# A graph network kernel: five chunks of edge numbers loaded ahead, and the packing's selections narrower and shared with ScalarE

## The chip, the cores and the metric

One NeuronCore of a Trainium2 chip runs the whole program. The metric is the device time of one execution in microseconds; lower is better. In these texts PE is TensorE, DVE is VectorE, ACT is ScalarE, POOL is GpSimd and SP is SyncE. ACTq and SPq are the parts of ACT and SP that issue transfers.

## The reference

There are 100,000 nodes with 32 features and 50,000 edges sorted by their destination. Three layers of message passing come first, with a normalisation:

```python
for _ in range(3):
    summed = segment_sum(x[src], dst, num_segments=N)   # N = 100000
    x = summed / max(count_of_dst, 1)
    final = final + x * 0.25
x = layernorm(x0 + final)
```

Then two small networks of two matrix products each run on every edge (on `x[dst]`, `x[src]` and 16 edge values), their results are summed by `dst` and by `src`, a third network runs on every node's two sums, and `layernorm(x + result)` is the output. That part is the same before and after the change apart from a few semaphores.

Only a node that receives an edge has a value other than zero after a layer, so in layers two and three only edges whose source itself receives an edge matter ("active" edges).

## The kernel before, in words

The edges are cut into NCH = 98 chunks of 512, each as U = 4 tiles of 128 edges, one edge to a lane: TILES = 392 tiles. `front()` does the three layers.

**The gathers.** For the first layer POOL issues one indirect gather for each tile (L429, 392 of them, 128 rows of 128 bytes each), into `ring`, which has room for 65 chunks. It starts when DVE has made `get[SRC]`, the source numbers turned so that each edge has its lane (L493). That comes from `nat`, the numbers loaded row by row by SP (L896, L898), padded (L901), made float by DVE (L477) and transposed by PE (L819). Gather n waits until gather n-8 (in chunks) has landed.

**The front of DVE.** While POOL gathers, DVE works through the index arithmetic in one long order: the padded numbers are written to DRAM (L905) and read back with their neighbours (`near`, L911 to L913), which L506 waits for. Runs of equal destinations are found, then selections of lanes are made and multiplied on PE to mark active nodes (L586) and to look them up (L643). ACT meanwhile issues nineteen transfers of weights (L1001), the last of them `b2nn`, which reads the same 32 floats for every one of 128 lanes and 16 repeats, 2,048 pieces of 128 bytes.

**The packing.** Each chunk's active edges are packed into CW = 2 tiles of 128. `slot` holds, for each edge, its place among the chunk's active edges (0 to 255), or -1. For each of the four tiles of a chunk DVE compares the numbers 0 to 255 (`steps`, f16) with the lane's slot and writes a 128x256 selection in bf16 into `pick[c % 2]` (L674):

```python
for u in range(U):
    ins = v.tensor_scalar(pick[h][:, u, :], steps[:, 0:CW * P], slot[...], None, ALU.is_equal)
ins.then_inc(pick_ready, 1)
```

PE multiplies each half of a selection with the edge's six values (`vals`) and sums over the four tiles (L870, 8 matmuls a chunk). DVE may write `pick` for chunk c only when PE has done chunk c-2 (`packed_ready`). ACT has no work in this stretch.

**The layers.** After the packing and some arithmetic DVE starts layer one: for each chunk one selection of lanes (L726), one product (L728), which waits for that chunk's gather, and four additions into `node_sums` (L746); ACT makes the other selections (L1042, L1047), PE the products (L888). When all sums are there SP stores them (L967), and POOL begins layer two's gathers (L446) when all those stores have landed. The chunk order is written out by hand everywhere; there is no planner.

Of the kernel before, what the change touches and what calls it, by code (L numbers as in the profile page):

```python
# [5 lines left out]
ALU = mybir.AluOpType  # L6
ACT = mybir.ActivationFunctionType
F32 = mybir.dt.float32
I32 = mybir.dt.int32
# [79 lines left out]
def gnn(nc, x, src, dst, edge_attr, W1f, b1f, W2f, b2f, W1b, b1b, W2b, b2b, W1n, b1n, W2n, b2n, out):  # L89
# [70 lines left out]
    with ExitStack() as ctx:  # L160
# [71 lines left out]
        def front():  # L232


            with ExitStack() as lctx:
                def tmp(name, shape, dt=F32):
                    return lctx.enter_context(nc.sbuf_tensor(name, shape, dt))
# [46 lines left out]
                off_lane, src_hot = [carve([P, CE], BF16, 2) for _ in range(2)], [carve([P, CE], BF16, 2) for _ in range(HOTS)]  # L284
                lane_p = carve([P, 1])
                lower, ones16, zeros16 = carve([P, P], BF16, 2), carve([P, P], BF16, 2), carve([P, P], BF16, 2)
# [8 lines left out]
                pick = [carve([P, U, CW * P], BF16, 2) for _ in range(2)]  # L295
                packed = carve([P, CTILES, V])
                assert taken[0] <= nat_words

                into = tmp("into", [P, TILES, WB])
                into_c = tmp("into_c", [P, CTILES, WC])  # L300
# [16 lines left out]
                def fsem(name):  # L317
# [8 lines left out]
                     "place_ready", "get_ready"))  # L326
                (dst_hot_ready, dst_hot_too, dst_off, marked, table_ready, off_ready, src_hot_ready, src_hot_too, looked, chosen_ready, act_ready, ranked,
                 vals_ready, pick_ready, packed_ready, rel_row_ready, rel_spread, list_ready, lanes_off) = (
                     fsem(n) for n in (
                         "dst_hot_ready", "dst_hot_too", "dst_off", "marked", "table_ready", "off_ready",  # L330
                         "src_hot_ready", "src_hot_too", "looked",
                         "chosen_ready", "act_ready", "ranked", "vals_ready", "pick_ready", "packed_ready",
                         "rel_row_ready", "rel_spread", "list_ready", "lanes_off"))
                slot_ready = fsem("slot_ready")
                kept = [fsem(f"kept{q}") for q in range(GATHERS)]
# [47 lines left out]
                def shared_under(c):  # L383
                    return max(c, 0) // 4
# [4 lines left out]
                with nc.Block() as block:  # L389
                    @block.gpsimd  # L390
                    def _(pool):
# [60 lines left out]
                    def _(dve):  # L452
# [361 lines left out]
                    def _(pe):  # L814
# [50 lines left out]
                        for c in range(NCH):  # L865
                            pe.wait_ge(pick_ready, c + 1)
                            for j in range(CW):
                                b, t = divmod(c * CW + j, PACK)
                                for u in range(U):
                                    ins = nc.tensor.matmul(bank[4 + b][:, t * V:(t + 1) * V],  # L870
                                                           pick[c % 2][:, u, j * P:(j + 1) * P], vals[:, c * U + u, :],
                                                           start=(u == 0), stop=(u == U - 1))
                            ins.then_inc(packed_ready, 1)
# [113 lines left out]
                    @block.scalar  # L987
                    def _(act):
                        act.wait_ge(emptied, 6)

# [14 lines left out]
                        for c in range(NCH):  # L1005
                            if not shared(c):
                                continue
                            hold(act, dst_hot_too, shared_under(c))
                            for u in range(U):
                                ins = nc.scalar.activation(off[:, u, :], lane_no[:, :], ACT.Square,  # L1010
                                                           bias=lane_at[:, c * U + u:c * U + u + 1], scale=2.0)
                            ins.then_inc(dst_off, 1)
                            act.wait_ge(dst_off, shared_under(c) + 1)
                            hold(act, marked, c - HOTS + 1)
                            nc.scalar.activation(dst_hot[c % HOTS], off[:, :, :], ACT.Relu, bias=one[:, 0:1],
                                                 scale=-1.0).then_inc(dst_hot_too, 1)
                        k = 0
                        for c in range(NCH):
                            if shared(c):
# [15 lines left out]
                        def lane_hots(n):  # L1035
# [8 lines left out]
                            ins.then_inc(lanes_off, 1)  # L1044
                            act.wait_ge(lanes_off, n + 1)
                            hold(act, summed, n - 1)
# [551 lines left out]
        def edges_fast():  # L1598


            with ExitStack() as lctx:
# [3 lines left out]
                def pair(name, shape, dt=F32):  # L1605
# [29 lines left out]
                    for n in ("rows_in", "attrs_in", "scattered", "at_in", "y_in"))  # L1635
# [3 lines left out]
                    "z0_ready", "sq0_ready", "var0_ready", "rs0_ready", "y0_ready", "source_chain"))  # L1639
                unpack_ready, s_hi_ready, s_rest_ready, s_mid_ready, s_lo_ready, rows_cleared = (sem(f"h_{n}") for n in (  # L1640
                    "unpack_ready", "s_hi_ready", "s_rest_ready", "s_mid_ready", "s_lo_ready", "rows_cleared"))
                (put_ready, same_ready, pick_ready, picked, placed, turned, turned_out, hid_mm, hid_ready,
                 flow_mm, y_lo_ready, summed, sums_ready, ech, hot_ready, hi_ready, rest_ready, mid_ready, lo_ready,
                 windowed, added, set_up, rank_ready, weight_ready, y_hi_ready, y_rest_ready, y_mid_ready) = (
                     sem(f"h_{n}") for n in (
                         "put_ready", "same_ready", "pick_ready", "picked", "placed", "turned",
                         "turned_out", "hid_mm", "hid_ready", "flow_mm", "y_lo_ready", "summed", "sums_ready", "chain",
                         "hot_ready", "hi_ready", "rest_ready", "mid_ready", "lo_ready", "windowed", "added", "set_up",
                         "rank_ready", "weight_ready", "y_hi_ready", "y_rest_ready", "y_mid_ready"))
                attr_main = edge_attr[0:(NCH - 1) * CE, :].rearrange("(c u p) d -> c p u d", p=P, u=U)  # L1650
# [11 lines left out]
                with nc.Block() as block:  # L1662
# [251 lines left out]
                    def _(pe):  # L1914
# [78 lines left out]
                    def _(act):  # L1993
# [75 lines left out]

                        act.wait_ge(rank_ready, 1)  # L2070
                        nc.scalar.activation(weight[:, :], rank[:, :], ACT.Exp).then_inc(weight_ready, 1)
                        for h in range(2):
                            nc.scalar.copy(bank[h][2 * D:3 * D, :], zeros[2 * D:3 * D, 0:CE]).then_inc(rows_cleared, 1)
                        square0(0)
# [292 lines left out]
```

## Time and profile before

| | us |
|---|---|
| three runs | 2520.51, 2525.89, 2528.72 (median 2525.89) |
| the profiled execution | 2521.53 |
| its span, first to last instruction | 2519.3 |
| DVE busy | 2047.7 (81%) |
| PE busy | 1740.0 (69%) |
| POOL busy | 1747.0 (69%) |
| ACT busy | 1210.6 (48%) |

The rows further down give busy time as the union of an engine's instructions, and "mean ns" or "took" as one instruction's own duration; instructions of one engine overlap, so the pace (start to start) is shorter than the duration. "Idle before it" is the time the engine stood still ahead of an instruction, with what released it. In DMA rows a share of 6.25% is one of the sixteen DMA engines busy all the time.

### The profile page before, as it was taken

What the parts mean: (1) busy time and instruction counts of PE and PEld (TensorE: products, weight loads), DVE (VectorE), ACT (ScalarE), POOL (GpSimd) and SP (SyncE); (2) the same over time, 40 slices, a digit from 0 to 9 for tenths busy, and PEclk for the clock granted to TensorE, in tenths of its full rate; (3) what the DMA queues carried; (4) which work ended last, traced back from release to release, by engine and by line L of the source; (5) the groups of instructions that cost most, each with busy time, mean ns of one, the idle gap of its engine ahead of it and who ended that gap; (6) DMA issues with size and microseconds to landing.
All of it is one profiled execution on the core that took longest, in us unless ns stands there. A gap on an engine that the chain in (4) does not pass through costs nothing. (4 is left out here: it accounts for less than half of the span.)

```text
span 2519.3 us, 61817 instructions
## 1 busy us (share of the span) xinstructions
PE 1740.0 (69%) x18555; PEld 1198.7 (48%) x18555; DVE 2047.7 (81%) x6323; ACT 1210.6 (48%) x2923; POOL 1747.0 (69%) x1492
## 2 busy tenths in 40 slices
PE   0234457765666566664888888888898788748886
PEld 0223346653333333332565555555565555536664
DVE  3998988885666688887898888888888888838887
ACT  0877047773444455554444444444444444325664
POOL 5877777766777676552688888888888888853331
PEclk9999997776666655555888888888888987869998
DMA  2045124446999533333555555555555555447775
GB/s 51 14 105 144 30 63 144 136 143 156 211 208 213 132 94 90 93 94 109 94 98 96 94 94 96 95 94 95 95 94 94 94 94 94 70 109 194 191 197 128
DMA packets 550465, 286.06 MB, mean 114 GB/s; under 512 B 351728, under 2 KB 468312, under 8 KB 550336
## 3 DMA queue, kind: packets, MB, share of 16 engines
q1 hardware_dynamic: 351484, 236.05, 34.0%
q0 software_dynamic: 87808, 22.57, 12.9%
q10 hardware_dynamic: 111044, 26.04, 5.3%
q8 instruction: 43, 0.70, 0.1%
q14 instruction: 86, 0.70, 0.1%
HBM read 180.97 MB, written 103.48 MB: 113 GB/s over the span
## 5 line engine op out<-in xcount | busy, mean ns | idle before, releaser
L1711 POOL DMA_INDIRECT backward<-h_sums,h_put_src x392 | 636.9, 1625 | 139.3 <-issue 82.9
L888 PE MATMUL bank<-spread,lanes 128*128 128x128 f32 (+1 forms) x1568 | 530.0, 498 | 292.3 <-DVE spread L728 211.2
L888 PEld LDWEIGHTS bank<-spread,lanes 128*128 128x128 f32 x1568 | 356.0, 286 | 465.6 <-ACT lanes L1047 253.7
L429 POOL DMA_INDIRECT ring<-in_x_dram,src_get x328 | 342.9, 1045 | 122.5 <-issue 97.2
L746 DVE TENSOR_TENSOR node_sums<-node_sums,bank 128x128 f32 (+1 forms) x784 | 276.4, 352 | 107.9 <-PE bank L888 31.5
L1701 POOL DMA_INDIRECT h_y_src<-y_rows,get_c x196 | 209.1, 1067 | 101.8 <-issue 101.5
L446 POOL DMA_INDIRECT late<-means,get_c x196 | 193.5, 987 | 108.2 <-issue 50.1
L1047 ACT ACTIVATE lanes<-off,one 128x256 f32<-128x256 f32 (+1 forms) x294 | 159.7, 543 | 219.3 <-PE bank L888 214.1
L446 POOL DMA_INDIRECT ring<-means,get_c x196 | 199.8, 1019 | 81.5 <-issue 59.5
L1973 PE MATMUL bank<-h_unpack,h_s_part 128*32 128x512 bf16 x588 | 200.9, 495 | 0.0
L1980 PE MATMUL bank<-h_feat_t,w1e 128*128 128x512 f32 x196 | 125.2, 725 | 64.7 <-ACT h_feat_t L2051 64.2
L1586 PE MATMUL bank<-h_hi,h_hot 128*128 128x32 bf16 x1568 | 132.0, 181 | 43.8 <-DVE node_sums L1594 43.2
L1924 PEld LDWEIGHTS bank<-h_y_hi,h_pick 128*128 128x128 bf16 x1568 | 120.5, 97 | 81.0 <-issue 81.0
L1577 DVE TENSOR_SCALAR h_hot<-steps,hot_at 128x512 bf16<-128x512 f16 x392 | 154.1, 394 | 0.0
L1924 PE MATMUL bank<-h_y_hi,h_pick 128*128 128x32 bf16 x1568 | 130.4, 179 | 26.6 <-DVE h_y_lo L1810 26.6
L2150 POOL COPY s_fb<-node_sums 128x512 f32 (+1 forms) x49 | 34.4, 703 | 162.3 <-PE bank L2177 153.8
L1586 PEld LDWEIGHTS bank<-h_hi,h_hot 128*128 128x128 bf16 x1568 | 122.4, 98 | 50.1 <-DVE node_sums L1594 47.6
L1938 PE MATMUL bank<-w2e,h_hid 128*128 128x64 f32 x784 | 128.3, 316 | 22.8 <-ACT h_hid L2061 19.2
L1938 PEld LDWEIGHTS bank<-w2e,h_hid 128*128 128x128 f32 x784 | 113.1, 222 | 50.3 <-ACT h_hid L2061 49.6
L1042 ACT ACTIVATE off<-lane_no,lane_c_at 128x128 f32<-128x128 f32 x392 | 135.0, 391 | 3.4
L1800 DVE TENSOR_SCALAR h_pick<-h_at,h_node_of 128x512 bf16<-128x512 f16 x392 | 131.1, 394 | 0.9 <-DMA h_at<-place_dram 0.9
L728 DVE TENSOR_TENSOR spread<-ring,into_c 128x512 f32<-128x512 f32 x98 | 67.8, 692 | 77.7 <-DMA ring<-means,get_c 75.7
(304 smaller groups left out, 5239.7 us busy)
## 6 DMA issues: line engine op xcount, KB each, us to landing
means<-node_sums SPq DMA_DIRECT2D x98, 256.0 KB
backward<-zeros SPq DMA_DIRECT2D x98, 256.0 KB
h_y_win<-y_lanes SPq DMA_DIRECT2D x392, 64.0 KB
h_rows<-src_padded SPq DMA_DIRECT2D x98, 256.0 KB
x_in<-means SPq DMA_DIRECT2D x49, 256.0 KB, 3.8
y_rows<-y_out SPq DMA_DIRECT2D x49, 256.0 KB, 2.3
y_lanes<-y_out SPq DMA_DIRECT2D x49, 256.0 KB, 2.7
h_at<-place_dram SPq DMA_DIRECT2D x98, 128.0 KB
```

The lines of the kernel that those rows point to most:

```text
L429: pool.indirect_dma_start(ring[n % RING][:, u, :], None, x, bass.IndirectOffsetOnAxis(get[SRC][:, n, u:u + 1].bitcast(U32), 0)).then_inc(g ...
L446: pool.indirect_dma_start(row[:, j, :], None, means[k - 1], bass.IndirectOffsetOnAxis(get_c[:, CW * c + j:CW * c + j + 1].bitcast(U32), 0) ...
L746: v.tensor_tensor(out=o, in0=o, in1=bank[n % 2][:, u * w * D:(u + 1) * w * D].rearrange("p (m d) -> p m d", m=w), op=ALU.add).then_inc(add ...
L888: ins = nc.tensor.matmul(bank[h][:, u * w:(u + 1) * w], lanes[h][:, u, :], spread[h][:, u * w:(u + 1) * w], start=True, stop=True)
L1047: nc.scalar.activation(lanes[h][:, 0:t, :], off[:, 0:t, :], ACT.Relu, bias=one[:, 0:1], scale=-1.0).then_inc(lanes_ready, 1)
L1577: return nc.vector.tensor_scalar(hot[:, u, :], steps[:, :], hot_at[:, bass.ds(c, 1), u:u + 1].squeeze(1), None, ALU.is_equal)
L1586: ins = nc.tensor.matmul(banks[u // 2][:, at:at + w], hot[:, u, m * P:(m + 1) * P], part[:, u, 0:w], start=(i == 0), stop=(i == len(parts) ...
L1701: pool.indirect_dma_start(y_src[n % AHEAD][:, j, :], None, means[2], bass.IndirectOffsetOnAxis(get_c[:, CW * n + j:CW * n + j + 1].bitcast ...
L1711: pool.indirect_dma_start(backward[u // 2], bass.IndirectOffsetOnAxis(ix_put[m % 2][:, u:u + 1].bitcast(U32), 0), sums[m % 2][:, u, 0:D], ...
L1924: ins = nc.tensor.matmul(y_bank[:, u * D:(u + 1) * D], pick[h][:, m, u * P:(u + 1) * P], part[:, u, m, :], start=(m == i == 0), stop=(m == ...
L1938: ins = nc.tensor.matmul(o, hid[h][:, u * P:(u + 1) * P], w2e[:, :], start=False, stop=(u == U - 1))
L1973: ins = nc.tensor.matmul(bank[h][3 * D:, :], part[:, a, :], unpack[h][:, a, :], start=(a == i == 0), stop=(a == CW - 1 and i == 2))
```

## The change

1. `first_ids`, 128 lanes by 20: the source numbers of the first FIRST = 5 chunks (2,560 edges) are loaded straight from `src`, one number of 4 bytes to a lane and tile, as the first transfer on ACT's queue. POOL's first 20 gathers take their indices from it and wait for it alone; the wait for `get_ready` moves behind them.
2. In the packing, tile 0 of each chunk has a selection 128 wide instead of 256 (its edges' slots cannot lie beyond 127), and PE leaves out its second half: 7 matmuls a chunk instead of 8.
3. In each even chunk the selection of tile 3 (one in eight) is made by ACT in two steps, `Square(2*step - 2*slot)` in f32 and `Relu(1 - that)` in bf16; PE waits for it besides DVE's. DVE makes `slot_no2` = -2 * slot for it.
4. Semaphores are merged or dropped (`dst_off` into `lanes_off`, `rows_cleared` into `weight_ready`, `rank_ready` into `set_up`), and one that nobody used (`vals_ready`) goes.

```diff
-                lane_p = carve([P, 1])
+                lane_p, slot_no2 = carve([P, 1]), carve([P, TILES])
...
+                pick_far = [carve([P, CW * P]) for _ in range(2)]
...
+                FIRST = 5
+                first_ids = tmp("first_ids", [P, FIRST * U], I32)
...
-                        pool.wait_ge(get_ready, 1)
+                        pool.wait_ge(first_in, 16)
                         for n in range(NCH):
+                            if n == FIRST:
+                                pool.wait_ge(get_ready, 1)
...
-                                    bass.IndirectOffsetOnAxis(get[SRC][:, n, u:u + 1].bitcast(U32), 0)
+                                    bass.IndirectOffsetOnAxis((get[SRC][:, n, u:u + 1] if n >= FIRST else
+                                                               first_ids[:, n * U + u:n * U + u + 1]).bitcast(U32), 0)
...
-                        v.tensor_scalar(slot, slot, -1.0, None, ALU.add).then_inc(slot_ready, 1)
-                        dve.wait_ge(slot_ready, 1)
+                        step(v.tensor_scalar(slot, slot, -1.0, None, ALU.add))
+                        v.tensor_scalar(slot_no2, slot, -2.0, None, ALU.mult).then_inc(slot_ready, 1)
...
-                            for u in range(U):
-                                ins = v.tensor_scalar(pick[h][:, u, :], steps[:, 0:CW * P],
+                            for u in range(U - (h == 0)):
+                                w = P if u == 0 else CW * P
+                                ins = v.tensor_scalar(pick[h][:, u, 0:w], steps[:, 0:w],
                                                       slot[:, c * U + u:c * U + u + 1], None, ALU.is_equal)
...
                             pe.wait_ge(pick_ready, c + 1)
+                            if c % 2 == 0:
+                                pe.wait_ge(pick_too, c // 2 + 1)
                             for j in range(CW):
                                 b, t = divmod(c * CW + j, PACK)
-                                for u in range(U):
+                                for u in range(j, U):
...
+                        with nc.allow_non_contiguous_dma(reason="one id to a lane"):
+                            act.dma_start(first_ids[:, :], src[0:FIRST * CE].rearrange("(t p) -> p t", p=P)
+                                          ).then_inc(first_in, 16)
                         act.wait_ge(emptied, 6)
...
+                        act.wait_ge(slot_ready, 1)
+                        for c in range(0, NCH, 2):
+                            i = c // 2
+                            hold(act, pick_too, i - 1)
+                            nc.scalar.activation(pick_far[i % 2], steps[:, 0:CW * P], ACT.Square,
+                                                 bias=slot_no2[:, c * U + U - 1:c * U + U], scale=2.0).then_inc(pick_off, 1)
+                            act.wait_ge(pick_off, i + 1)
+                            hold(act, packed_ready, c - 1)
+                            nc.scalar.activation(pick[0][:, U - 1, :], pick_far[i % 2], ACT.Relu, bias=one[:, 0:1],
+                                                 scale=-1.0).then_inc(pick_too, 1)
...
-                        setup = Chain(dve, set_up, 11)
+                        setup = Chain(dve, set_up, 12)
...
-                        v.tensor_scalar(rank[:, :], rank[:, :], -1.1, 70.0, ALU.mult, ALU.add).then_inc(rank_ready, 1)
+                        setup.step(v.tensor_scalar(rank[:, :], rank[:, :], -1.1, 70.0, ALU.mult, ALU.add))
...
-                        pe.wait_ge(set_up, 11)
-                        pe.wait_ge(rows_cleared, 2)
+                        pe.wait_ge(set_up, 12)
+                        pe.wait_ge(weight_ready, 3)
```

## Rows read from the trace of the kernel before

**Rows 1.** Windows: stretch, its length, busy per engine, clock, DMA share, GB/s.

```profile
46.80:248.40 201.60, 67.78 (x1191) 52.96 (x1191) 182.90 (x993) 148.13 (x269) 158.63 (x142) 1.00 0.37 87
248.40:328.80 80.40, 37.36 (x780) 28.86 (x780) 80.39 (x393) 0.00 (x0) 60.90 (x65) 1.00 0.17 33
...
340.80:572.40 231.60, 159.68 (x784) 139.22 (x784) 184.84 (x589) 180.50 (x450) 164.00 (x165) 0.76 0.44 132
572.40:2519.30 1946.90, 1472.05 (x15778) 975.47 (x15778) 1581.65 (x4285) 882.00 (x2204) 1335.13 (x1078) 0.77 0.58 120
```

**Rows 2.** Timeline, the front: start, length, instruction, idle before it and releaser.

```profile
26.45 0.76 DVE L477 TENSOR_SCALAR node_sums<-node_sums 98x512 f32<-98x512 int32 x2 [24.10 <-DMA node_sums<-pad_row]
...
29.91 1.18 POOL L429 DMA_INDIRECT ring<-in_x_dram,src_get  x1 [22.89 <-DVE src_get L493]
...
46.86 0.44 DVE L506 TENSOR_SCALAR node_sums<-node_sums 98x544 f32<-98x544 int32 x1 [14.66 <-DMA node_sums<-dst_padded]
...
248.41 80.44 DVE L674 TENSOR_SCALAR node_sums<-steps,node_sums 128x256 bf16<-128x256 f16 x392
328.77 0.68 DVE L678 CAST node_sums<-bank 98x512 f16<-98x512 f32 x1
...
340.97 0.67 DVE L728 TENSOR_TENSOR spread<-ring,into 128x512 f32<-128x512 f32 x1
```

**Rows 3.** Timeline, turn from the first layer to the second.

```profile
554.35 0.68 DVE L728 TENSOR_TENSOR spread<-ring,into 128x512 f32<-128x512 f32 x1
...
568.06 0.69 DVE L728 TENSOR_TENSOR spread<-ring,into 128x512 f32<-128x512 f32 x1
...
553.83 0.95 POOL L429 DMA_INDIRECT ring<-in_x_dram,src_get  x1 [0.30 <-issue]
576.81 0.94 POOL L446 DMA_INDIRECT ring<-means,get_c  x1 [22.03 <-DMA means<-node_sums]
```

**Rows 4.** The selections of the packing, DVE: duration, first and last start.

```profile
L674 DVE TENSOR_SCALAR node_sums<-steps,node_sums x392: 266/276/432, 248.4 to 328.6; 128x256 bf16<-128x256 f16 x196
```

**Rows 5.** Timeline, DVE instructions of 512 and of 49 elements, and the next start.

```profile
134.83 0.19 DVE L609 TENSOR_SCALAR node_sums<-node_sums 128x49 int32<-128x49 int32 x1
134.93 0.18 DVE L610 TENSOR_SCALAR node_sums<-node_sums 128x49 int32<-128x49 int32 x1
...
145.82 0.35 DVE L638 TENSOR_SCALAR node_sums<-node_sums 128x512 bf16<-128x512 f16 x1
146.09 0.26 DVE L643 SCALAR_TENSOR_TENSOR node_sums<-node_sums,bank 128x49 f32<-128x49 f32 x1
```

**Rows 6.** Timeline, a constant-operand instruction of 392 elements, and the next start.

```profile
242.95 0.36 DVE L652 TENSOR_SCALAR node_sums<-node_sums 128x392 bf16<-128x392 int32 x1
243.23 0.42 DVE L653 TENSOR_SCALAR inactive<-node_sums 128x392 f32<-128x392 int32 x1
```

**Rows 7.** Timeline, TensorE in the packing, one chunk.

```profile
289.74 0.37 PE L870 MATMUL bank<-node_sums 128*128 128x6 bf16 x8 [0.42 <-DVE node_sums L674]
```

**Rows 8.** ScalarE, squares and thresholds: duration min/median/max.

```profile
L1023 ACT ACTIVATE node_sums<-node_sums x38: 705/707/721, 120.7 to 238.6; 128x512 bf16<-128x512 f16 x38
...
L1047 ACT ACTIVATE lanes<-off,one x294: 507/508/617, 342.9 to 1160.3; 128x256 f32<-128x256 f32 x98, 128x384 f32<-128x384 f32 x49
```

**Rows 9.** Lines, to 560 us: ScalarE squares of 128 elements, busy and mean ns.

```profile
L1042 ACT ACTIVATE off<-lane_no,lane_at 128x128 f32<-128x128 f32 x287 | 94.1, 390 | 1.5
```

**Rows 10.** Timeline: last constant of POOL; ACT and SP issue transfers.

```profile
6.36 0.66 POOL L418 TENSOR_SCALAR_AFFINE_SELECT before<-before 128x512 f32<-128x512 f32 x1
...
12.48 0.40 ACTq L1001 DMA_DIRECT2D b2nn<-in_L_gnn_b2n_dram  x1
26.40 0.35 SPq L905 DMA_DIRECT2D dst_padded<-node_sums  x1
...
43.04 0.33 SPq L911 DMA_DIRECT2D node_sums<-dst_padded  x1
```

**Rows 11.** DMA queues, 30 to 38 us: packets, MB, share of 16 engines.

```profile
q10 hardware_dynamic: 631, 0.08, 5.4%
```

**Rows 12.** DMA queues, 10.1 to 11.8 us.

```profile
q10 hardware_dynamic: 219, 0.00, 6.5%
```

**Rows 13.** DMA queues, 578 to 580 us.

```profile
DMA packets 2159, 0.37 MB, mean 186 GB/s; under 512 B 2091, under 2 KB 2119, under 8 KB 2159
...
q1 hardware_dynamic: 2105, 0.34, 95.2%
```

**Rows 14.** DMA queues, 40.1 to 42.1 us.

```profile
q1 hardware_dynamic: 261, 0.29, 40.6%
q0 software_dynamic: 190, 0.10, 30.5%
```

More of the change, by code:

```diff
@@ L326, in front @@
                      "place_ready", "get_ready"))
-                (dst_hot_ready, dst_hot_too, dst_off, marked, table_ready, off_ready, src_hot_ready, src_hot_too, looked, chosen_ready, act_ready, ranked,
-                 vals_ready, pick_ready, packed_ready, rel_row_ready, rel_spread, list_ready, lanes_off) = (
+                (dst_hot_ready, dst_hot_too, marked, table_ready, off_ready, src_hot_ready, src_hot_too, looked, chosen_ready, act_ready, ranked,
+                 pick_ready, packed_ready, rel_row_ready, rel_spread, list_ready, lanes_off) = (
                      fsem(n) for n in (
-                         "dst_hot_ready", "dst_hot_too", "dst_off", "marked", "table_ready", "off_ready",
+                         "dst_hot_ready", "dst_hot_too", "marked", "table_ready", "off_ready",
                          "src_hot_ready", "src_hot_too", "looked",
-                         "chosen_ready", "act_ready", "ranked", "vals_ready", "pick_ready", "packed_ready",
+                         "chosen_ready", "act_ready", "ranked", "pick_ready", "packed_ready",
                          "rel_row_ready", "rel_spread", "list_ready", "lanes_off"))
+                pick_off, pick_too = fsem("pick_off"), fsem("pick_too")
+                first_in = fsem("first_in")
                 slot_ready = fsem("slot_ready")
@@ L866, in _ @@
                             pe.wait_ge(pick_ready, c + 1)
+                            if c % 2 == 0:
+                                pe.wait_ge(pick_too, c // 2 + 1)
                             for j in range(CW):
                                 b, t = divmod(c * CW + j, PACK)
-                                for u in range(U):
+                                for u in range(j, U):
                                     ins = nc.tensor.matmul(bank[4 + b][:, t * V:(t + 1) * V],
                                                            pick[c % 2][:, u, j * P:(j + 1) * P], vals[:, c * U + u, :],
-                                                           start=(u == 0), stop=(u == U - 1))
+                                                           start=(u == j), stop=(u == U - 1))
                             ins.then_inc(packed_ready, 1)
@@ L1011, in _ @@
                                                            bias=lane_at[:, c * U + u:c * U + u + 1], scale=2.0)
-                            ins.then_inc(dst_off, 1)
-                            act.wait_ge(dst_off, shared_under(c) + 1)
+                            ins.then_inc(lanes_off, 1)
+                            act.wait_ge(lanes_off, shared_under(c) + 1)
                             hold(act, marked, c - HOTS + 1)
@@ L1044, in lane_hots @@
                             ins.then_inc(lanes_off, 1)
-                            act.wait_ge(lanes_off, n + 1)
+                            act.wait_ge(lanes_off, shared_under(NCH) + n + 1)
                             hold(act, summed, n - 1)
@@ L1639, in edges_fast @@
                     "z0_ready", "sq0_ready", "var0_ready", "rs0_ready", "y0_ready", "source_chain"))
-                unpack_ready, s_hi_ready, s_rest_ready, s_mid_ready, s_lo_ready, rows_cleared = (sem(f"h_{n}") for n in (
-                    "unpack_ready", "s_hi_ready", "s_rest_ready", "s_mid_ready", "s_lo_ready", "rows_cleared"))
+                unpack_ready, s_hi_ready, s_rest_ready, s_mid_ready, s_lo_ready = (sem(f"h_{n}") for n in (
+                    "unpack_ready", "s_hi_ready", "s_rest_ready", "s_mid_ready", "s_lo_ready"))
                 (put_ready, same_ready, pick_ready, picked, placed, turned, turned_out, hid_mm, hid_ready,
                  flow_mm, y_lo_ready, summed, sums_ready, ech, hot_ready, hi_ready, rest_ready, mid_ready, lo_ready,
-                 windowed, added, set_up, rank_ready, weight_ready, y_hi_ready, y_rest_ready, y_mid_ready) = (
+                 windowed, added, set_up, weight_ready, y_hi_ready, y_rest_ready, y_mid_ready) = (
                      sem(f"h_{n}") for n in (
@@ L1648, in edges_fast @@
                          "hot_ready", "hi_ready", "rest_ready", "mid_ready", "lo_ready", "windowed", "added", "set_up",
-                         "rank_ready", "weight_ready", "y_hi_ready", "y_rest_ready", "y_mid_ready"))
+                         "weight_ready", "y_hi_ready", "y_rest_ready", "y_mid_ready"))
                 attr_main = edge_attr[0:(NCH - 1) * CE, :].rearrange("(c u p) d -> c p u d", p=P, u=U)
@@ L2068, in body @@
                                 take_sums(c - 1, 1 - h)
-                        act.wait_ge(rank_ready, 1)
+                        act.wait_ge(set_up, 2)
                         nc.scalar.activation(weight[:, :], rank[:, :], ACT.Exp).then_inc(weight_ready, 1)
                         for h in range(2):
-                            nc.scalar.copy(bank[h][2 * D:3 * D, :], zeros[2 * D:3 * D, 0:CE]).then_inc(rows_cleared, 1)
+                            nc.scalar.copy(bank[h][2 * D:3 * D, :], zeros[2 * D:3 * D, 0:CE]).then_inc(weight_ready, 1)
                         square0(0)
```

## The prediction

> **What bounds the kernel now.** I read the busy shares by stretch first, then the timeline of the front, then who waits in the first layer, then the DMA queues.
>
> The windows [rows 1] cut the span where the work changes. The reader is to see that VectorE has the packing to itself: from 248.4 to 328.8 us it is busy for 80.39 of 80.40 us, while ScalarE has nothing to do. In layer one, from 340.8 to 572.4 us, VectorE's busy time is only 184.84 of 231.60 us, but the remainder is its own sequencer reading window bases ahead of the additions, not a wait for anyone.
>
> The timeline of the front [rows 2] shows that VectorE's order of work is one chain. L506 starts at 46.86 us, after 14.66 us of idleness that a transfer ends; from there VectorE stands still only for fractions of a microsecond until the packing begins at 248.41, the packing ends at 328.77 and the first product of layer one starts at 340.97. Two other waits stand in front: L477 for the padded numbers (26.45) and POOL for `get` (29.91).
>
> The turn into layer two [rows 3] says which stream ends layer one. POOL starts its last first-layer gather at 553.83 and is done with it at 554.8; with some 2 us to land, the last chunk is there at about 556.8. VectorE takes that chunk at 568.06. So the gathers have 11.3 us of slack against VectorE, and VectorE sets the end of layer one. POOL's first gather of layer two waits for the stored sums (22.03 us idle, start 576.81). Everything from 572.4 on, 1946.90 us [rows 1], hangs on that moment and isn't touched by the change, so a microsecond won on VectorE's chain before 568 us is a microsecond off the span, as long as the gathers don't become late.
>
> **The packing.** 392 selections take 80.44 us [rows 2], 0.205 us from start to start, although one lasts 0.276 [rows 4]. A chunk is 0.821 us. 49 selections leave VectorE: 49 x 0.205 = 10.05 us. 98 become 128 wide. The trace has no such form. A selection of 512 elements of the same kind has its successor 0.27 us later [rows 5], so 256 elements more cost 0.065 us, and 128 fewer save 0.033: 98 x 0.033 = 3.2 us. The bounds: nothing saved (a fixed cost that width does not touch), or the pace of the 49-element instructions, 0.10 us [rows 5], which would save 98 x 0.105 = 10.3 us. I take 3.2, because the 512 row has the same operands and the 49 row a constant in place of a per-lane number. Together 13.3 us, between 10.0 and 20.3.
>
> Added on VectorE is `slot_no2`, 392 elements with a constant: 0.28 us to the next start [rows 6]. The first even chunk waits for ScalarE's two steps, about 1.0 us, against 0.58 us for VectorE's own three selections: 0.3 us once. That leaves 12.7 us.
>
> Does another engine now set the pace? A pair of chunks costs VectorE 2 x 0.172 + 5 x 0.205 = 1.37 us. ScalarE's square of 256 elements lies between 0.390 us for 128 [rows 9] and 0.707 for 512 [rows 8], by a straight line 0.50; its threshold of 256 took 0.508 [rows 8]. That is 1.0 us a pair, 0.36 less than VectorE's. Its threshold may start only when PE has done the chunk two before; the round from there through the threshold (0.51), PE (0.37, [rows 7]) and two hand-overs of 0.05 is 0.98 us, also under 1.37. The tight one is PE after an odd chunk. The last selection starts, takes 0.276, then a hand-over of 0.05 and PE's 0.37 follow and another hand-over: 0.75 us. VectorE comes to the instruction that waits for it 0.205 + 0.58 = 0.79 us after the same start. The cover is 0.04 us a pair; were each hand-over 0.05 longer, 49 waits of 0.06 would cost 3 us. I take 0 and keep 5 for the range.
>
> **The early numbers.** The load is 2,560 pieces of 4 bytes at the head of ACT's queue. Three rows bound it. 2,048 pieces of 128 bytes made up nearly all of 2,105 packets in 2 us with the sixteen engines 95.2% busy [rows 13]: in proportion 2.1 to 2.5 us for 2,560. `b2nn`, also 2,048 pieces of 128 bytes but all read from the same 128 bytes, moves 631 packets in 8 us, 12.7 ns each, at 5.4% [rows 11]; 2,560 at that pace are 32.5 us. The four bias loads in pieces of 4 bytes give 219 packets in 1.7 us, 7.8 ns each [rows 12], which makes 20 us. The new load reads 2,560 different numbers in 10 KB, over all 128 lanes; that is nearest to the first. I take 2.1 us.
>
> The Trainium skill, "DMA: Bandwidth & Descriptors", section "Rules for kernel authors", says that a last dimension which is not contiguous becomes one descriptor per element; that speaks against this load. By its section "Why a DMA increments its semaphore by 16 and not by 1" the number of engines is the largest one up to 16 that divides the slowest dimension of both sides, which would be 16 for 128 lanes. Both together would be the short load, 160 pieces on each engine.
>
> Issued at about 1 us and landed by 5, it is there before POOL has done its constants at 7.0 [rows 10]. So the gathers start at 7.0 instead of 29.9, 22.9 us sooner, and 20 of them at 1.25 us reach to 32, when `get` is ready. Ended by 532, the stream leaves VectorE 10 chunks more without it. VectorE's steps from 554.35 to 568.06 are 6 in 13.71 us, 2.285 each; from 340.97 to 554.35 they are 91 in 213.4, 2.345 [rows 2, 3]: 10 x 0.06 = 0.6 us. That is all that the early start earns, because the stream had 11.3 us of slack and VectorE gains less than that.
>
> It has a price. `b2nn` is issued at 12.48, and while it runs (from 14 to about 41 us) nothing else moves [rows 11]: SP's write of the padded numbers, issued at 26.40, is followed by the read back only at 43.04 [rows 10], and the gathers issued from 29.9 on move at 40.1 to 42.1 us [rows 14]. L506 waits for that read back. The load can push `b2nn` and so L506 back by up to its own 2.1 us, or by nothing, since ACT's nineteen issues set their own pace. And at 41 us about 22 gathers wait to move instead of 9; 190 packets in 2 us are 6 gathers [rows 14], so the 13 more take 4 us of a queue that shares the engines with the padded numbers, of which the 3.8 us from 43.04 to 46.86 can lose one or two. I take 2 us together, 0 to 6 in the range. VectorE's wait at L477 may grow as well, but 14 us of idleness stand behind it.
>
> POOL's single gather of 18.8 us at 72 us stays. The semaphores of the edge part cost one wait on VectorE, below 0.1 us.
>
> **The sum.** -12.7 + 2.0 - 0.6 = -11.3 us. On the profiled execution (2521.53 with its span of 2519.3 and 2.2 around it) that is 2510.2. This execution was 4.4 us under the median, so against the median of 2525.89 the time is 2514.6.
>
> **The rivals.**
> - *The front gives it back.* The transfers that L506 waits for come 6 to 13 us later because of the crowd after `b2nn`, or a load of some 8 us. For it speaks that the crowd is real; against it that the engines have little else to do. Result: 2519 to 2526, within 0.3%.
> - *PE or ScalarE paces the packing.* If the hand-overs are 0.15 longer, the pair takes 1.52 us, the saving is 49 x (1.64 - 1.52) = 6 us and the result 2521. For it speaks the cover of 0.04 us, against it that a hand-over measures 0.05.
> - *The load crawls, and the kernel is slower.* One mechanism: the small reads go one behind another, as those of `b2nn` do, and `b2nn` starts only after them. At 12.7 ns the load ends at 34.5 us instead of 4; with the weights behind it `b2nn` begins near 40 instead of 14, so L506 moves by 26 us and the result is 2525.9 - 13.3 + 26 = 2538.6. At 7.8 ns L506 moves by some 13 us, which is no change. It decides from a delay of 21 us on. For it speak two rows out of three; against it that those two read the same few bytes and this one does not.
> - *The change does nothing because the gathers end layer one.* Had they no slack, only their start would count. The 11.3 us speak against it.
>
> **How the numbers follow.** Forecast 0.60, front gives it back 0.20, pacing 0.08, crawling load 0.10, the last 0.02. A measurement of this kernel tells a change from none at about 0.3%, 7.6 us. The forecast's own range is 20.3 - 0.6 + 0.6 = 20 us gained at most (nothing lost in the front), 12.7 + 0.6 - 6 = 7 at least: 2506 to 2519. The range of 8 in 10 takes in the forecast, the first two rivals and leaves out the crawling load: 2507 to 2527. Faster by over 0.3%: 0.60; within: 0.30 (both middle rivals, and part of the crawling load); slower: 0.10.
>
> **What would show it.** In the changed trace: gathers from about 7 us and `first_ids` landed before; L506 at 47 to 51; the packing's first to last selection in 66 to 70 us, VectorE without waits in it, ScalarE some 1.0 us a pair; the first product of layer one about 11 us sooner; the last gather near 532 and layer two's first near 566. The prediction is wrong if L506 comes after 53, if VectorE waits for PE in the packing, or if the last chunk's product waits for a gather.

## The result

The changed kernel took 2516.47 us (median of 6 runs, 2511.44 to 2520.66), the kernel before 2524.46 (6 runs, 2519.55 to 2528.72): ratio 0.9961, 95% interval [0.9945, 0.9976]. It is 8.0 us faster, against 11.3 forecast. In a later set of runs on another chip the ratio was 0.9962 [0.9950, 0.9974], 2515.82 against 2525.68.

The profiled execution took 2511.44 us with a span of 2509.5, 9.8 less than before. The windows of the changed kernel, in the columns of [rows 1]; the stretches are the middle of VectorE's front, the packing, and layer one:

```profile
53.89:255.93 202.04, 68.07 (x1191) 53.05 (x1191) 183.78 (x995) 147.99 (x269) 158.96 (x142) 1.00 0.36 88
255.93:320.21 64.28, 34.70 (x683) 26.25 (x683) 64.06 (x345) 44.54 (x98) 49.15 (x50) 1.00 0.17 35
332.52:564.00 231.48, 160.72 (x784) 140.07 (x784) 184.30 (x588) 180.46 (x450) 162.87 (x164) 0.73 0.44 132
```

The middle of the front is 202.04 us long, 0.4 more than before (201.6, [rows 1]), which is the new `slot_no2`. The packing is 64.28 against 80.4. ScalarE, idle there before, is busy for 44.54 us, and VectorE for 64.06 of 64.28. Its timeline:

```profile
255.93 1.45 DVE L683 TENSOR_SCALAR node_sums<-steps,node_sums 128x128 bf16<-128x128 f16 x7
257.60 62.69 DVE L683 TENSOR_SCALAR node_sums<-steps,node_sums 128x128 bf16<-128x128 f16 x336 [0.22 <-PE bank L881]
320.21 0.68 DVE L687 CAST node_sums<-bank 98x512 f16<-98x512 f32 x1
...
332.52 0.67 DVE L737 TENSOR_TENSOR spread<-ring,into 128x512 f32<-128x512 f32 x1
```

There is one wait of 0.22 us for PE, after the first pair; then 336 selections run without a stop. The first product of layer one starts at 332.52 in place of 340.97 [rows 2], 8.45 us sooner. But the packing alone is 16.1 us shorter. The timeline of the front tells where the rest went (ACTq and SPq issue transfers; the last column is the idle time and what ended it):

```profile
0.79 0.45 ACTq L1001 DMA_DIRECT2D first_ids<-in_src_dram  x1
...
2.00 7.71 ACTq L1015 DMA_DIRECT2D w1e<-in_L_gnn_W1f_dram  x2
...
18.34 1.18 POOL L436 DMA_INDIRECT ring<-in_x_dram,first_ids  x1 [11.33 <-DMA first_ids<-in_src_dram]
...
19.02 0.39 ACTq L1015 DMA_DIRECT2D b2nn<-in_L_gnn_b2n_dram  x1
...
20.84 0.35 SPq L916 DMA_DIRECT2D dst_padded<-node_sums  x1
20.90 0.76 DVE L485 TENSOR_SCALAR node_sums<-node_sums 98x512 f32<-98x512 int32 x2 [18.54 <-DMA node_sums<-pad_row]
...
49.98 0.33 SPq L922 DMA_DIRECT2D node_sums<-dst_padded  x1
...
53.89 0.44 DVE L514 TENSOR_SCALAR node_sums<-node_sums 98x544 f32<-98x544 int32 x1 [27.20 <-DMA node_sums<-dst_padded]
```

L514 (L506 before) starts at 53.89 in place of 46.86 [rows 2]. Two issues of weights took ACT 7.71 us, `b2nn` is issued at 19.02 in place of 12.48 [rows 10], and the read back of the padded numbers is issued at 49.98 in place of 43.04. POOL's first gather waits until 18.34 for `first_ids`. The padded numbers are there sooner than before, at 20.90 in place of 26.45, since `b2nn` no longer crosses their load; nothing comes of it, for L514 stands still for 27.20 us.

At the end of layer one, as in [rows 3]:

```profile
544.12 0.94 POOL L436 DMA_INDIRECT ring<-in_x_dram,src_get  x1 [0.30 <-issue]
...
559.89 0.68 DVE L737 TENSOR_TENSOR spread<-ring,into 128x512 f32<-128x512 f32 x1
...
568.44 0.94 POOL L454 DMA_INDIRECT ring<-means,get_c  x1 [23.38 <-DMA means<-node_sums]
```

VectorE takes the last chunk at 559.89 (568.06 before), and layer two's first gather is at 568.44 (576.81). The remaining 1.4 us of the span's 9.8 lie behind that gather; over the three profiled executions of the kernel before, of the changed one and of the changed one again, that last stretch takes 1942.5, 1941.1 and 1947.9 us, so such a difference says nothing.

### The profile page after: what moved, and what is told of

It is laid out like the page before. It is cut to its first block and busy times, and to the rows that moved or that the text cites. A ratio compares the mean times of both kernels' runs of the same rounds, so it can differ in the third digit from the quotient of the medians.

```text
span 2509.5 us, 61769 instructions
## 1 busy us (share of the span) xinstructions
PE 1740.3 (69%) x18457; PEld 1197.1 (48%) x18457; DVE 2035.4 (81%) x6275; ACT 1254.9 (50%) x3021; POOL 1750.5 (70%) x1492
## 5 line engine op out<-in xcount | busy, mean ns | idle before, releaser
L899 PE MATMUL bank<-spread,lanes 128*128 128x128 f32 (+1 forms) x1568 | 538.8, 502 | 281.8 <-DVE spread L737 197.7
L436 POOL DMA_INDIRECT ring<-in_x_dram,src_get x308 | 323.9, 1052 | 93.9 <-issue 91.7
L1610 PE MATMUL bank<-h_mid,h_hot 128*128 128x32 bf16 x1568 | 130.1, 179 | 0.2 <-issue 0.2
```

The lines of the kernel that those rows point to most:

```text
L436: pool.indirect_dma_start(ring[n % RING][:, u, :], None, x, bass.IndirectOffsetOnAxis((get[SRC][:, n, u:u + 1] if n >= FIRST else first_id ...
L899: ins = nc.tensor.matmul(bank[h][:, u * w:(u + 1) * w], lanes[h][:, u, :], spread[h][:, u * w:(u + 1) * w], start=True, stop=True)
L1610: ins = nc.tensor.matmul(banks[u // 2][:, at:at + w], hot[:, u, m * P:(m + 1) * P], part[:, u, 0:w], start=(i == 0), stop=(i == len(parts) ...
```

## The experiments

All times are medians, all ratios are against the kernel before, run at the same time, with the 95% interval. "Last product" is the last L728 of layer one.

**The packing alone.** The early numbers are taken out:

```diff
-                        pool.wait_ge(first_in, 16)
+                        pool.wait_ge(get_ready, 1)
...
-                            if n == FIRST:
-                                pool.wait_ge(get_ready, 1)
...
-                            act.dma_start(first_ids[:, :], src[0:FIRST * CE].rearrange("(t p) -> p t", p=P)
-                                          ).then_inc(first_in, 16)
```

> The packing's two edits without the early numbers (the gathers wait for get_ready as before). Theory (the early load's own pieces hold up ACT's queue, so b2nn and the read back come 7 us late, and the packing alone saves 16): L506 back at 46.9 us, packing 64.3 us long, first product of layer one at 325; the last gather is issued at 554 as before, so VectorE, now 16 us ahead of 568, waits for it, the last product at about 557, gain 11 to 12 us, more than the whole change gave (8 to 10). Rival (the 7 us belong to the packing's new tiles or semaphores, not to the load): L506 at 54 here too and a gain of 8 to 9 with no wait for gathers.

Measured: 2517.91 us, ratio 0.9972 [0.9961, 0.9984], 7.8 us faster. The 7 us of the front do not belong to the packing: the packing starts at 248.8 and the first product is at 325.4, 15.6 us sooner than before. Yet the last product, at 561.96, is only 6 sooner. The first line has VectorE's waits for gathers in layer one (us in total, how many, the longest), the others POOL's last gather and the instruction of VectorE that waits for it:

```profile
DVE lanes L729 <- DMA ring<-in_x_dram,src_get: 8.3, 3, 5.3
...
556.72 0.94 POOL L431 DMA_INDIRECT ring<-in_x_dram,src_get  x1 [0.30 <-issue]
...
561.75 0.29 DVE L729 TENSOR_SCALAR lanes<-steps,lane_at 128x128 f32<-128x128 f16 x1 [5.32 <-DMA ring<-in_x_dram,src_get]
```

VectorE waited 8.3 us for gathers, 5.3 of them for the last chunk. The gather issued at 556.72 ended on POOL at 557.66 and released VectorE at 561.75, 4.1 us later, not 2; over the eight runs whose layer one ended in such a wait it was 3.2 to 4.1. So the slack of the gathers before was some 9 to 10 us, not 11.3. The stream itself also took 2.6 us more here (526.6 from the first to the last start, 523.9 before); as it varies between 523.6 and 528.2 over ten of the traces, I read no cause from that. The gain expected here, 11 to 12, was missed for these two reasons. The measured 7.8 is near the 8 to 9 of the rival, but its sign, a late L506, is absent: the instruction starts at 47.05 here.

**The early numbers alone.** The packing is that of before (four selections of 256 on VectorE, 8 matmuls).

> The early numbers alone, the packing as before. Theory: L506 at 54, first product at 348, the gathers end at 545 with 30 us of slack, layer one ends 7 us later than before: slower by 6 to 7.5 us. Rival (an early start of the gathers is worth something itself): no change or faster by up to 3 us.

Measured: 2533.38 us, ratio 1.0024 [1.0011, 1.0037], 6 to 8 us slower. The timeline gives the reason by itself:

```profile
18.50 1.18 POOL L436 DMA_INDIRECT ring<-in_x_dram,first_ids  x1 [11.47 <-DMA first_ids<-in_src_dram]
...
256.06 81.51 DVE L682 TENSOR_SCALAR node_sums<-steps,node_sums 128x256 bf16<-128x256 f16 x392
...
349.64 0.67 DVE L736 TENSOR_TENSOR spread<-ring,into 128x512 f32<-128x512 f32 x1
```

The packing starts 7.65 us late, the first product 8.67, and the last product is at 573.9 in place of 568.1. An earlier start of the gathers buys nothing as long as VectorE ends the layer.

**The changed kernel again.**

> The changed kernel once more beside the other two, so that all are compared in the same rounds: faster than before by 7 to 10 us.

Measured: 2515.82 us, ratio 0.9962 [0.9950, 0.9974]. Beside the packing alone (2517.91) the early numbers gain 2.1 us, which is within the intervals of the two; in the profiles the last product stands at 559.9 to 561.1 against 562.0.

**The narrower selections alone.** No early numbers, and all four selections on VectorE.

```diff
-                            for u in range(U - (h == 0)):
+                            for u in range(U):
                                 w = P if u == 0 else CW * P
```

> Only the narrower selections (tile 0 at 128 wide, PE's second half of it left out), no work on ScalarE, no early numbers. If a selection of 128 costs 0.143 us from start to start, as the whole packing of 64.3 us suggests, the packing is 392 x 0.205 - 98 x 0.062 = 74.3 us; if it costs 0.172, as predicted, 77.2 us and the extra saving came from less work beside it.

Measured: one run, 2526.15 us, whose total tells nothing by itself; packing from 248.7 to 326.0 us, 77.3. The predicted price of a selection of 128 was right. In the traces its successor starts 0.163 us later, against 0.196 for one of 256, in most cases. The mean of 0.205 before holds 47 steps of about 0.26 among 391; this run still has 36; with one selection in eight on ScalarE only 2 of 244 wide ones are that long. Together the 47 exceed the others by 2.8 us, and the packing gained some 3 us more than forecast. What makes those steps long was not tested, but they go with POOL's gathers: before, all 47 end 0.15 to 0.20 us after a gather has started, and in this run 34 of 36 end 1.05 to 1.10 us after.

**The loads of numbers on sixteen engines.** On the changed kernel:

```diff
-                            sp.dma_start(nat[k][0:NCH - 1, :], ids[0:whole].rearrange("(c e) -> c e", e=CE)
-                                         ).then_inc(ids_in, 16)
+                            even = (NCH - 1) // 16 * 16
+                            sp.dma_start(nat[k][0:even, :], ids[0:even * CE].rearrange("(c e) -> c e", e=CE)
+                                         ).then_inc(ids_in, 16)
+                            sp.dma_start(nat[k][even:NCH - 1, :], ids[even * CE:whole].rearrange("(c e) -> c e", e=CE)
+                                         ).then_inc(ids_in, 16)
```

(The two waits for `ids_in` grow from 64 to 96 with it.)

> The changed kernel with each load of 97 rows of numbers cut into 96 rows and one row. Theory (97 is a prime, so all rows go over one DMA engine, and the early load's share on that engine alternates with them, 87 ns each): q1's 2,048-byte packets of the loads pass in 2 to 3 us in place of 17, the early numbers are there at 5 to 6 us, the first gather starts at 7, ACT's second issue no longer takes 7.7 us, b2nn is issued at 12.5 to 13.5, L506 at 44 to 48. Layer one ends 7 us sooner than in the changed kernel: gain against before 15 to 17 us. Rival (the 4-byte pieces are slow themselves): first gather stays near 18, L506 near 54.

Measured: 2485.35 us, ratio 0.9839 [0.9823, 0.9856]; 39 us faster, far more than expected. The DMA queues say what the row loads did to the early numbers (columns as in [rows 11]). First the changed kernel from 5 to 8 us, then this one from 2 to 5 us:

```profile
q1 hardware_dynamic: 35, 0.07, 6.1%
q10 hardware_dynamic: 35, 0.00, 0.7%
```

```profile
q10 hardware_dynamic: 2631, 0.02, 50.1%
q1 hardware_dynamic: 221, 0.36, 49.4%
```

In the changed kernel 35 packets of each queue pass in 3 us, and 6.1% is one engine: the engine that carries all 97 rows alternates one row of 2,048 bytes (some 86 ns) with one number of 4 bytes. Its sixteenth of the 2,560 numbers, 160, needs some 14 us for that (an estimate: 160 times 86 ns), although the other fifteen were done by 5 us. Here 2,631 and 221 packets pass in 3 us and both queues share all engines. The first gather starts at 7 us. What I had not expected is the rest: SP now writes the padded numbers at 6.7 and reads them back at 10.8, before `b2nn` is issued at 13.3, so L514 starts at 15.1 and not at 44 to 48. The profiled execution has its last product at 536.6, 31.4 us sooner than before.

**`b2nn` once to a lane.** The row load is as in the changed kernel; the 32 values are read 128 times and not 2,048 times, and ScalarE copies the repeats.

```diff
-                            (b2nn[:, :, :], b2n.unsqueeze(0).unsqueeze(0).broadcast_to([P, Q, D])),
+                            (b2nn[:, 0, :], b2n.unsqueeze(0).broadcast_to([P, D])),
...
+                        nc.scalar.copy(b2nn[:, 1:, :], b2nn[:, 0:1, :].broadcast_to([P, Q - 1, D]))
```

> The changed kernel with b2nn loaded once to a lane (128 pieces in place of 2,048) and repeated by ScalarE on chip. Theory (b2nn's pieces of one address hold every engine for 27 us and L506 waits for that): the written numbers are read back at 24 to 26, L506 at 27 to 31, 24 us sooner; VectorE would reach the last chunk at 536, but the gathers, begun at 18, end at 545, so layer one ends at about 548 in place of 560: gain against before 20 to 22 us. Rival (the crowd of early gathers holds the read back): L506 stays above 45.

Measured: 2508.72 us, ratio 0.9937 [0.9921, 0.9954], 15.5 us faster. Two waits for transfers in its front, and VectorE's waits for gathers in layer one:

```profile
18.68 1.18 POOL L436 DMA_INDIRECT ring<-in_x_dram,first_ids  x1 [11.66 <-DMA first_ids<-in_src_dram]
...
28.73 0.44 DVE L514 TENSOR_SCALAR node_sums<-node_sums 98x544 f32<-98x544 int32 x1 [1.70 <-DMA node_sums<-dst_padded]
...
DVE lanes L735 <- DMA ring<-in_x_dram,src_get: 14.8, 5, 4.9
```

L514 is at 28.73 in place of 53.89: `b2nn` was the wait, not the crowd of gathers. The gathers now end layer one, 14.8 us of waiting, as expected, but with the last product at 550.3 and not at some 548, since the last one landed 3.8 us after POOL was done with it. That is 17.8 us sooner than before; the medians give 15.5, from four executions of which the profiled one (2497.59) was 11 us faster than the others, so the two do not contradict each other.

**Both load edits, with and without the early numbers.**

> Both load edits on the changed kernel. Theory: L506 at 13 to 18, gathers from 7 us, their last at 533, layer one ends at about 536, the gathers now its bound: gain against before 30 to 34 us. Rival (VectorE's front has another wait behind, the base numbers or the lane rows): first product of layer one later than 300 and a gain under 25.

> The same without the early numbers: the first gather waits for get_ready, which should come at 10 to 12 us. With the gathers as the bound of layer one each microsecond of their start counts now: 3 to 5 us slower than with them. Rival (the early numbers are worth nothing): equal within 1 us.

Measured: 2496.11 us, ratio 0.9886 [0.9867, 0.9906], and 2497.39 us, 0.9889 [0.9867, 0.9911]. L514 is at 14, the first product at 292, but the last one at 538.5 and 542.8: VectorE waits 17.4 us for gathers in the first. The early numbers are worth 4.3 us at the last product, 1.3 in the medians. It was strange that adding an edit that made the front faster still cost 11 us against the row loads alone, the more so as the last products of the two profiled executions are only 1.9 us apart (536.6 and 538.5). Four more runs look at that.

**Row loads again, both loads again, row loads without early numbers, row loads on the kernel before.**

> The changed kernel with the loads of 96 rows once more. By the front and layer one alone (last product 31.5 us earlier than before) the time is 2493; the four runs so far had 2482 to 2487. If those 8 us belong to the kernel they come again (2483 to 2488), if they were that chip's luck it is 2490 to 2495.

> The changed kernel with both load edits once more, beside the one with the rows alone. Layer one ended at 538.6 and 536.7 in the two, so they should differ by 2 us; they differed by 11 in the medians. If the difference is real it comes again, and a stretch after layer one must show it.

> The packing's edits and the loads of 96 rows, without the early numbers. L506 at 14 to 15, the first gather at 10 in place of 7.3, and with the gathers as the bound of layer one 2 to 3 us slower than the kernel that has the early numbers too. Rival (the early numbers' 20 gathers are worth their full 25 us once the gathers bound the layer): 15 us or more slower; it can only be so if the numbers were not turned until 25 us.

> The kernel before with nothing but the loads of 96 rows and one row. Theory (the change moved the smaller of two things: the front's transfers, not the packing, had most to give): L506 at 14 to 15, packing 80.4 us, first product at 311 to 313, last product near 540, gain 26 to 28 us, so that the packing's 16 us add only 1 to 4 us on top of it because the gathers then end layer one. Rival (both gains add): 10 us or more behind the kernel with everything.

| kernel | us | ratio |
|---|---|---|
| row loads on the changed kernel | 2480.50 | 0.9824 [0.9808, 0.9839] |
| the same without early numbers | 2485.04 | 0.9847 [0.9825, 0.9870] |
| both load edits | 2493.01 | 0.9860 [0.9845, 0.9875] |
| row loads on the kernel before | 2496.30 | 0.9872 [0.9857, 0.9887] |

The difference came again, 12.5 us in the medians. The profiled executions differ by 16.3 us, of which 10.6 have arisen by the last product of layer one, and those lie in POOL's stream. First the kernel with the row loads:

```profile
39.91 3.69 DVE L594 TENSOR_TENSOR node_sums<-lane_no,node_sums 128x512 bf16<-128x512 f32 x6
40.08 4.34 POOL L436 DMA_INDIRECT ring<-in_x_dram,src_get  x1 [0.30 <-issue]
...
43.68 1.28 ACT L1027 ACTIVATE off<-lane_no,lane_at 128x128 f32<-128x128 f32 x4 [8.85 <-DMA b2nn<-in_L_gnn_b2n_dram]
44.72 0.94 POOL L436 DMA_INDIRECT ring<-in_x_dram,src_get  x1 [0.30 <-issue]
...
45.77 0.59 PE L849 MATMUL bank<-node_sums 128*128 128x3 bf16 x16 [3.65 <-ACT node_sums L1032]
...
46.18 1.90 DVE L594 TENSOR_TENSOR node_sums<-lane_no,node_sums 128x512 bf16<-128x512 f32 x3 [2.59 <-PE bank L849]
```

Then the one with both edits:

```profile
40.50 22.01 DVE L594 TENSOR_TENSOR node_sums<-lane_no,node_sums 128x512 bf16<-128x512 f32 x36
40.68 18.78 POOL L436 DMA_INDIRECT ring<-in_x_dram,src_get  x1 [0.30 <-issue]
...
59.76 0.94 POOL L436 DMA_INDIRECT ring<-in_x_dram,src_get  x1 [0.30 <-issue]
```

Here VectorE makes 36 selections (L594) almost without a gap, and the one gather that POOL started 0.2 us after the first of them takes 18.78 us in place of 0.94. In the other kernel ScalarE's share of these selections comes late, as it waited for `b2nn` until 43.68; PE and VectorE therefore stop after six, and the gather takes 4.34. The 392 gathers take 515.8 us from first to last start there, 526.0 here, and layer one's last product comes at 527.2 and 537.9.

That does not belong to the kernel as such. The first profiled execution of the row loads, the same kernel, looked like this:

```profile
42.97 1.28 ACT L1027 ACTIVATE off<-lane_no,lane_at 128x128 f32<-128x128 f32 x4 [4.93 <-DMA b2nn<-in_L_gnn_b2n_dram]
43.24 16.50 DVE L594 TENSOR_TENSOR node_sums<-lane_no,node_sums 128x512 bf16<-128x512 f32 x27
...
43.42 15.16 POOL L436 DMA_INDIRECT ring<-in_x_dram,src_get  x1 [0.30 <-issue]
```

There ScalarE had `b2nn` 0.3 us before VectorE's first selection, VectorE ran on, the gather took 15.16 us and the last product came at 536.6. So the slow `b2nn` load had a use only where it came late enough, in three of the four traces with the row loads and the slow load. How often the other executions have the short gather no trace tells, and the 11 us between the medians of the first set stay unexplained.

What ends the long gather can be read in part. The merged rows above leave out gaps under 0.1 us, but the records have them. In four traces VectorE first pauses 3.5 us (three of them) or 14.35 us after the gather's start, for 2.59, 1.05, 0.09 and 0.08 us, and the gather ends 0.82 us after the pause begins, each time. In the ten others VectorE does not pause for 19.8 us, and the gather ends at 18.78, a microsecond before the pause. So a short pause of VectorE frees the gather, and something else ends it without one. That is read from the fourteen traces; no run made that stretch of selections longer or shorter by itself.

With a stream that short the two streams end layer one nearly together (in the profiled execution of 2479.94 us VectorE waits 1.5 us for gathers), and the gains add: the packing and the early numbers together are worth 15.8 us over the row loads alone (2480.50 against 2496.30), where I expected 1 to 4. The early numbers have 4.5 of them in the medians, with intervals that overlap, and 2.1 at the last product. The changed kernel with the row loads, 2480.50 us, is the fastest of all: 47 us under the kernel before and some 35 under the changed one.

## Why the prediction was right, and where it was wrong

**The direction and what bounds the kernel.** Right: VectorE's chain up to the end of layer one set the time, and a gain on it reached the end (8.17 us at the last product, 8.0 in the medians).

**The packing.** Forecast 12.7 saved with what is added, measured 80.4 - 64.3 - 0.4 = 15.7. The narrow price was right (77.3 us measured alone, 77.2 forecast). The 49 selections moved to ScalarE were forecast at 10 and brought 13.0, from 77.3 to 64.3. ScalarE's two steps took 0.493 and 0.508 us as forecast:

```profile
L1048 ACT ACTIVATE node_sums<-steps,node_sums x49: 492/493/508, 256.0 to 318.0; 128x256 f32<-128x256 f16 x49
...
L1052 ACT ACTIVATE node_sums<-node_sums,one x49: 507/508/508, 256.6 to 318.8; 128x256 bf16<-128x256 f32 x49
```

The term was 3 us too small, and nearly all of that is the long steps of VectorE that vanished. PE never set the pace beyond one wait of 0.22.

**The early numbers, the step that failed.** I took 2 us for what they cost in the front; it was 7.0. Their own duration was sized rightly for fifteen of sixteen engines: 2,337 packets between 2 and 5 us. I put "landed by 5" without asking what else lay on the engines at that time. The two loads of 97 rows kept one engine busy for some 17 us (an estimate: 194 rows at 86 ns), the numbers' share on it went at its pace, ACT's next issues took 7.7 us (1.9 with the rows on sixteen engines), and `b2nn`, whose 27 us L506 waits for, started 6.5 us later. The trace of the kernel before showed it: q1, with the rows, has one sixteenth of the engines' time there. From 8 to 10 us, in the columns of [rows 11]:

```profile
q1 hardware_dynamic: 24, 0.05, 6.3%
```

I did not hold that against the new load. With the rows on sixteen engines the early numbers delay `b2nn` by 1.1 us (13.38 against 12.30) and L506 by 0.5 (14.47 against 13.96). The Trainium skill's rule that I cited ("DMA: Bandwidth & Descriptors", "Why a DMA increments its semaphore by 16 and not by 1") holds for the new load and, applied to the 97 rows, names the single engine too: no number from 2 to 16 divides 97, and the trace agrees, with packets of one queue at 6.1%. Of the crowd of gathers behind `b2nn`, for which I had set one or two microseconds, little is left: 49.98 to 53.89 is 3.9 us, 43.04 to 46.86 was 3.8.

By its own signs the prediction was wrong here: it had named L506 after 53 as one (it came at 53.89), and VectorE waiting for PE in the packing as another (the one wait of 0.22 us). The third, the last chunk's product waiting for a gather, did not come. That the sum still came within 3.3 us is luck in part: 5 us too little for the front and 3 too little for the packing have opposite signs.

**The gathers.** Forecast to start at 7.0, measured 18.34, for the same reason. "That is all that the early start earns", 0.6 us, was wrong too. The slack was 9 to 10 us and not 11.3, the packing gained more than forecast, and without the early numbers VectorE waits 8.3 us in layer one. They cost 7 us in the front and take away that wait: about nothing in sum (2.1 us in the medians).

**The rivals.** "The front gives it back" had 0.20, with L506 6 to 13 us late, from the crowd of gathers or from a load of some 8 us. L506 did come 7.0 late, for the second of these reasons in the main; the result that went with it, 2519 to 2526, did not come, because the packing gained more. The crawling load did not come as stated, one piece behind another on all engines; its milder relative, behind the rows on one engine, did. "The gathers end layer one" had 0.02 and is what happens to the packing alone.

## What to carry to other kernels

Before a transfer is priced, look at which engines carry what lies beside it: here 97 rows lay on one engine and 96 on sixteen, and the small load with a share on the one engine landed 13 us later than its other fifteen shares. A slack between two streams is measured with the landing time, from the end of an issue to the release of the one who waits. When one stream gains, compare the gain with the slack of each other stream; here the first 9 us were free and the next were not. And before a difference between two kernels is put down to a trace, compare two traces of one kernel.

## What the runs showed of the hardware

- In the changed kernel one DMA engine alternated strictly between two queues, packet by packet: 35 and 35 in 3 us, although their sizes were 4 and 2,048 bytes.
- 2,048 reads of one and the same 128 bytes went at 12.7 ns each [rows 11]. Hardly anything else moved meanwhile, but not nothing: from 30 to 38 us of the kernel before no other packet, although POOL issued seven gathers in that time; from 28 to 34 us of the changed one 32 packets of gathers; with the row loads 144 packets of q1 from 18 to 40 us. 2,560 reads of different numbers of 4 bytes went at 1.3 ns each (2,337 packets in 3 us). That the common address is the reason was not tested.
- A gather of POOL that takes 0.94 us took 18.78 in ten traces in which VectorE ran comparisons of f32 to bf16 (128x512) without a pause for 19.8 us. In four traces with an earlier pause, of 0.08 us at the least, it ended 0.82 us after the pause began, at 4.33 to 15.16. In the packing, where VectorE is as busy with comparisons of one f16 operand, the gathers took 0.94 to 1.06.
- From the end of the last gather on POOL to the release of VectorE: 3.2 to 4.1 us in eight traces.
